# A decoder layer on one core: rotating queries and keys in tiles of matching halves, joined by transfers

### What is the reference?

```python
def _rotate_half(x):
    x1, x2 = jnp.split(x, 2, axis=-1)
    return jnp.concatenate((-x2, x1), axis=-1)

q = (h @ wq + bq).reshape(b, s, H, HD).transpose(0, 2, 1, 3)     # H, HD = 16, 128
k = (h @ wk + bk).reshape(b, s, H, HD).transpose(0, 2, 1, 3)
v = (h @ wv + bv).reshape(b, s, H, HD).transpose(0, 2, 1, 3)
q = q * cos + _rotate_half(q) * sin
k = k * cos + _rotate_half(k) * sin
scores = jnp.einsum('bhqd,bhkd->bhqk', q, k) / math.sqrt(HD)
scores = jnp.where(causal[None, None], scores, jnp.finfo(jnp.float32).min)
probs = jax.nn.softmax(scores.astype(jnp.float32), axis=-1).astype(q.dtype)
out = jnp.einsum('bhqk,bhkd->bhqd', probs, v)
out = out.transpose(0, 2, 1, 3).reshape(b, s, H * HD)
return out @ wo + bo
```

### Which lines change?

The chunks of query and key weights are written so that the low 64 features of query and key come out of one projection and the high 64 of both out of the other. The biases and the sines are laid out to match. VectorE then rotates both with full-height operations: two products with the sines, two with the cosines, one subtraction, one addition. The results are in tiles with queries on partitions 0 to 63 and keys on 64 to 127, and four transfers per head, each of 64 partitions, put them together into the query and key tiles that the scores read. SyncE's queue issues them between the chunk loads. GpSimd rotates no more. In batches 0 to 2 the low half of a head's output is now made by VectorE with one operation, as it was in the last batch; the subtracting matmul and ScalarE's second operation go.

```diff
+def last_use(chunk):
+    kind, i, s = chunk
+    return {"v": G2 * i + G2 - 2, "qk": 2 * i, "wo": s + 2 if s < STEPS - 1 else s}.get(kind, STEPS)
...
+            def raw_part(m, i, n):
+                raw = raw_at(m)
+                if CHUNKS[mine[m]][0] != "qk":
+                    return raw[:, CH // n * i:CH // n * (i + 1)]
+                z, j = divmod(i, n // 2)
+                k = 2 * KC // (n // 2)
+                return raw.rearrange("p (h c z d) -> p z h c d", c=2, z=2, d=P // 2)[:, z, k * j:k * (j + 1)]
...
+                    def rope_move(h):
+                        for i in range(2):
+                            sp.wait_ge(s_["a_free"], a_pos["qk", h, i] + 1)
+                            if h >= 2 and i == 0:
+                                sp.wait_ge(s_["b_full"], 2 * (h - 1))
+                            for w in range(2):
+                                half = P // 2
+                                sp.dma_start(qr[half * i:half * (i + 1), h % 2, w],
+                                             rp[half * w:half * (w + 1), i]).then_inc(s_["rope_q"], 16)
...
-                        for n in range(PRE, CHUNK_AT["w1", 2]):
+                        for n in range(PRE, NRING):
                             load_chunk(n)
+                        for s in range(STEPS):
+                            if s < H2:
+                                rope_move(s)
+                            for n in range(NRING, CHUNK_AT["w1", 2]):
+                                if last_use(CHUNKS[n - NRING]) == s:
+                                    load_chunk(n)
...
                     def scores(h):
-                        if by_pool:
-                            pe.wait_ge(s_["rope_f"], len(by_pool) * (h + 1))
-                        for w in by_dve:
-                            pe.wait_ge(s_["a_free"], a_pos["qk", h, w] + 1)
+                        pe.wait_ge(s_["rope_q"], 64 * (h + 1))
...
-                    def subtract_hi(h):
-                        pe.wait_ge(s_["o_hi"], h + 1)
-                        nc.tensor.matmul(PS[:, 7], negb, op_at(h // G2)[:, 0, h % G2], start=False, stop=True,
-                                         skip_group_check=True).then_inc(s_["o_rest"], 1)
...
-                            if s >= 3 and scan_beside:
-                                act.wait_ge(s_["o_rest"], h + 1)
-                                nc.scalar.activation(op_at(h // G2)[:, 1, h % G2], PS[:, 7], ACT.Identity,
-                                                     bias=col("bv2", h)).then_inc(s_["o_lo"], 1)
...
-                    def rope_in(s, w):
+                    def rope(s):
+                        srcs = [PS[:, a_bank[Af.n + i]] for i in range(2)]
+                        bias = [bqk[:, i, s:s + 1] for i in range(2)]
+                        if s:
+                            dve.wait_ge(s_["a_free"], a_pos["qk", s - 1, 1] + 1)
+                        for i in range(2):
+                            dve.wait_ge(s_["a_full"], Af.n + i + 1)
+                            nc.vector.scalar_tensor_tensor(sines[1 - i], srcs[i], bias[i], ropet[:, 1], ALU.add,
                                                            ALU.mult).then_inc(*own.one())
+                        for i in range(2):
+                            nc.vector.scalar_tensor_tensor(srcs[i], srcs[i], bias[i], ropet[:, 0], ALU.add,
                                                            ALU.mult).then_inc(*own.one())
                             dve.wait_ge(*own.now())
+                            if s and i == 0:
+                                dve.wait_ge(s_["rope_q"], 64 * s)
+                            nc.vector.tensor_tensor(rp[:, i], srcs[i], sines[i],
+                                                    ALU.add if i else ALU.subtract).then_inc(*Af.one())
...
-                            if s >= 3 and not scan_beside:
+                            if s >= 3:
                                 out_lo(s - 3)
                             for i in units:
                                 scan(i)
```

More of the change, by code:

```diff
@@ L187 @@
 NUNIT = NU * DS
-POOL_ROPE = ()
 SCAN_BESIDE = [[]] + [list(range(NU * _s, NU * (_s + 1))) for _s in range(DS)]
@@ L211 @@
 q_part q_rest q_parts m_parts ones pv1 on_hi on_lo z_silu gated cx_hi cx_lo pad_zero conv_done
-u_done sp_log delta_done du_done da_done bx_done prod_done y_acc rope_in rope_f rope_hi
+u_done sp_log delta_done du_done da_done bx_done prod_done y_acc rope_q rope_hi
 rope_lo nmax2 exp2 sum_inv p_norm o_hi o_lo router_in router_exp comb hm_hi hm_lo x_added dve_own
-pe_split pe_lo neg_ident o_rest act_own m_full g_free gelu y_free w_full w_free x2_out x2_in
+pe_split pe_lo neg_ident act_own m_full g_free gelu y_free w_full w_free x2_out x2_in
 """.split()
@@ L252, in build @@
         causb = sb("causb", [P, P], BF16)
+        bqk = sb("bqk", [P, 2, H2])
         par = sb("par", [P, NPAR])
@@ L372, in halves @@
             return a.rearrange("p (a n) -> p a n", a=2)
-        rother = (halves(rtmp), halves(turned_in))
+        sines = (rtmp, turned_in)
         pf_off = ((0, P, 3 * P, 6 * P), (more0 + 3 * P, 14 * P, more0, 10 * P))
@@ L444, in run, with pair_part, as_part @@
             dl_out, du_out = (mem_first.dl, mem_first.du) if alone else (mem_later.dl, mem_later.du)
+            def raw_part(m, i, n):
[5 more added lines that the diff above has]
+                return raw.rearrange("p (h c z d) -> p z h c d", c=2, z=2, d=P // 2)[:, z, k * j:k * (j + 1)]
+            def pair_part(m, half, i, n):
+                to = pair[:, m % NPAIR, half]
+                if CHUNKS[mine[m]][0] != "qk":
+                    return to[:, CH // n * i:CH // n * (i + 1)]
+                z, j = divmod(i, n // 2)
+                k = 2 * KC // (n // 2)
+                return to.rearrange("p (h z c d) -> p z h c d", c=2, z=2, d=P // 2)[:, z, k * j:k * (j + 1)]
+            def as_part(m, a):
+                return a if CHUNKS[mine[m]][0] != "qk" else a.rearrange("p (h c d) -> p h c d", c=2, d=P // 2)
             mine = list(range(NCH_ALONE)) if alone else list(range(NCH_ALONE, NCH)) if first else []
             fxt = ht if alone or first else htx
-            by_pool = POOL_ROPE if scan_beside else (0, 1)
-            by_dve = [w for w in range(2) if w not in by_pool]
             spa = spa_alone if alone else spa_later
@@ L939, in _ @@
                                 project_qk(s + 1, 0 if wos else 1)
-                            if s >= 3 and scan_beside:
-                                subtract_hi(s - 3)
                             if turning:
@@ L979, in split @@
                             for q in range(KC):
-                                n, c = KC * m + q, slice(D * q, D * (q + 1))
+                                n = KC * m + q
                                 if n >= len(SPLIT_BANKS):
                                     pe.wait_ge(s_["pe_lo"], n + 1 - len(SPLIT_BANKS))
-                                nc.tensor.matmul(split_bank(n), identf[:], raw_at(m)[:, c], start=True, stop=False)
-                                nc.tensor.matmul(split_bank(n), negb, pair[:, m % NPAIR, 0, c], start=False,
+                                nc.tensor.matmul(as_part(m, split_bank(n)), identf[:], raw_part(m, q, KC), start=True, stop=False)
+                                nc.tensor.matmul(as_part(m, split_bank(n)), negb, pair_part(m, 0, q, KC), start=False,
                                                  stop=True).then_inc(s_["pe_split"], 1)
@@ L1220, in chunk_hi @@
                             act.wait_ge(s_[f"pair_out{m % NPAIR}"], 16 * (m // NPAIR))
-                        nc.scalar.activation(pair[:, m % NPAIR, 0], raw_at(m), ACT.Copy).then_inc(s_["ch_hi"], 1)
+                        if CHUNKS[mine[m]][0] == "qk":
+                            nc.scalar.activation(pair_part(m, 0, 0, 2), raw_part(m, 0, 2), ACT.Copy).then_inc(*own.one())
+                            nc.scalar.activation(pair_part(m, 0, 1, 2), raw_part(m, 1, 2), ACT.Copy).then_inc(s_["ch_hi"], 1)
+                        else:
+                            nc.scalar.activation(pair[:, m % NPAIR, 0], raw_at(m), ACT.Copy).then_inc(s_["ch_hi"], 1)
                         if m:
@@ L1231, in chunk_lo @@
                             act.wait_ge(s_["pe_split"], n + 1)
-                            nc.scalar.activation(pair[:, m % NPAIR, 1, D * q:D * (q + 1)], split_bank(n),
+                            nc.scalar.activation(pair_part(m, 1, q, KC), as_part(m, split_bank(n)),
                                                  ACT.Copy).then_inc(s_["pe_lo"], 1)
@@ L1358, in _ @@
                         nc.scalar.activation(causb[:], causf, ACT.Copy).then_inc(*own.one())
-                        nc.scalar.activation(ropet[:], ropet[:], ACT.Copy, scale=SCALE2 ** 0.5).then_inc(*own.one())
+                        nc.scalar.activation(ropet[:, 0], ropet[:, 0], ACT.Copy, scale=SCALE2 ** 0.5).then_inc(*own.one())
+                        half = P // 2
```

(24 more changed lines are left out.)

### Where does the old version spend its time?

How to read it: one execution, slowest core, us unless ns; L and a number is a source line. 1 busy time by engine, 2 the same in 40 slices (tenths; PEclk the granted TensorE clock), 3 DMA queues, 4 the chain that set the end, 5 groups by cost and what they waited for, 6 DMA issues and landing times. The chain is left out here.

```text
span 2676.9 us, 28385 instructions
## 1 busy us (share of the span) xinstructions
PE 2225.4 (83%) x9976; PEld 999.0 (37%) x9976; DVE 1842.8 (69%) x2613; ACT 1322.8 (49%) x2269; POOL 1056.9 (39%) x500
## 2 busy tenths in 40 slices
PE   3467566799978888899987888899987888899989
PEld 1222112355543223445543223345543223455544
DVE  5678885899974654899974663899974663544431
ACT  6445554565552555565552455465552455243431
POOL 2677871476632011376633011376643011211121
PEclk7777768899998999899998999899998999899989
DMA  5585521422214102322215102222215002211111
GB/s 203 175 224 198 184 72 32 176 81 95 95 53 84 45 17 79 119 95 86 87 59 98 44 9 84 100 98 95 95 56 105 33 13 87 91 48 64 63 60 64
DMA packets 74366, 238.48 MB, mean 89 GB/s; under 512 B 10912, under 2 KB 27808, under 8 KB 55024
## 3 DMA queue, kind: packets, MB, share of 16 engines
q1 hardware_dynamic: 48880, 152.76, 19.0%
q10 hardware_dynamic: 25344, 83.90, 9.4%
HBM read 190.35 MB, written 41.68 MB: 87 GB/s over the span
## 5 line engine op out<-in xcount | busy, mean ns | idle before, releaser
L2142 DVE TENSOR_REDUCE nm<-PS 128x1 f32<-128x512 f32 x512 | 333.1, 681 | 201.7 <-PE PS L1024 200.4
L1622 POOL TENSOR_TENSOR ys<-ys,region 128x1024 f32<-128x1024 f32 x128 | 340.6, 2662 | 256.0 <-DVE region L1843 256.0
L1633 POOL TENSOR_TENSOR region<-region 128x1024 f32<-128x1024 f32 x128 | 375.5, 2935 | 70.9 <-DVE region L1825 33.2
L1516 ACT ACTIVATE region<-PS 128x1024 f32<-128x1024 f32 x256 | 257.9, 1022 | 234.8 <-PE PS L1035 230.7
L414 PE MATMUL PS<-ht,pair 128*128 128x512 bf16 x768 | 302.9, 394 | 76.5 <-PEq L431 25.5
L415 PE MATMUL PS<-ht,pair 128*128 128x512 bf16 x768 | 301.6, 393 | 0.0
L416 PE MATMUL PS<-ht,pair 128*128 128x512 bf16 x768 | 301.0, 392 | 0.0
L1024 PE MATMUL PS<-region 96*128 96x512 bf16 x512 | 215.2, 428 | 84.5 <-DVE nm L2142 82.3
L1839 DVE TENSOR_TENSOR_SCAN region<-region 128x1024 f32<-128x1024 f32 x96 | 273.7, 2851 | 0.7 <-POOL region L1633 0.7
L1035 PE MATMUL PS<-region 99*128 99x512 bf16 x512 | 204.9, 421 | 38.3 <-ACT region L1516 36.7
L1293 ACT ACTIVATE region<-PS 128x512 f32<-128x512 f32 (+1 forms) x192 | 100.8, 525 | 224.6 <-PE PS L783 219.1
(11 more groups left out here) (230 smaller groups left out, 4185.7 us busy)
## 6 DMA issues: line engine op xcount, KB each, us to landing
pair<-pair_d SPq DMA_DIRECT2D x96, 1024.0 KB, 4.9
region<-xd_d ACTq DMA_DIRECT2D x128, 256.0 KB, 3.4
pair<-chunks ACTq DMA_DIRECT2D x24, 1024.0 KB, 7.4
pair_d<-pair ACTq DMA_DIRECT2D x24, 1024.0 KB, 4.8
region<-stk_d SPq DMA_DIRECT2D x120, 128.0 KB, 5.5
stk_d<-region SPq DMA_DIRECT2D x20, 384.0 KB, 2.9
xt<-x SPq DMA_DIRECT2D x4, 1024.0 KB, 6.3
x_d<-xt SPq DMA_DIRECT2D x4, 1024.0 KB, 4.4
```

Source lines behind the costliest of these rows:

```text
L1516: nc.scalar.activation(pt1[:, n % 2, q - 1:q + 1], src, ACT.Exp, scale=SCALE1).then_inc(*Bf.one())
L1622: nc.gpsimd.tensor_tensor(y, y, mem.bx[:, i % 2], ALU.add).then_inc(s_["y_acc"], 1)
L1633: nc.gpsimd.tensor_tensor(mem.bx[:, i % 2], mem.du[:, NE * u:NE * (u + 1)], mem.bb[:, s % 2].unsqueeze(1).to_broadcast([P, NE, S]), ALU.mu ...
L2142: nc.vector.tensor_reduce(nm1[:, c % 2, i:i + 1], src, AX.X, ALU.max, negate=True).then_inc(*Af.one())
```

### How long did it take before?

| | |
|---|---|
| measured time, median of 3 | 2682.27 us (2680.32 to 2683.39) |
| profiled execution | 2678.82 us, its span 2676.9 us |
| TensorE (PE) busy | 2225.4 us, 83% |
| VectorE (DVE) busy | 1842.8 us, 69% |
| ScalarE (ACT) busy | 1322.8 us, 49% |
| GpSimd (POOL) busy | 1056.9 us, 39% |
| mean granted TensorE clock | 0.905 |
| transfer of 128 KB (stk_d), issue to landing | 5.5 us, median |
| transfer of a 1 MB chunk (pair_d), issue to landing | 4.9 us, median |
| bytes moved by transfers | 238.48 MB |

### Did it help?

The edit hardly moved the run time (-0.21%).

The changed kernel takes 2679.84 us, median of 20 runs (2675.47 to 2682.32), against 2684.95 us (2678.58 to 2692.02) for the kernel before in as many runs: ratio 0.9979, 95% interval 0.9972 to 0.9987. That is 5 us of the 24 us that were forecast.

The account below looks back on a forecast made before the run. With the scan beside the attention, TensorE and VectorE were both taken as nearly full, VectorE mostly setting the pace. 2682 - 24 + 1 = about 2659 us, range 2638 to 2679 us.

Parts of the forecast that it names:

- Two half-height products fewer, 1.53 us a step: VectorE's rotation of query and key, batches 0 to 2: one full-height product replaces two half-height ones each, saving 1.53 us a step.
- VectorE mostly sets the pace: Attention with the scan beside it, batches 0 to 2: VectorE has almost no gap in a 17.0 us step.
- TensorE loses the 61.6 us that it stood before the subtracting matmul, so it can follow: Batches 0 to 2: 48 subtracting matmuls and 61.6 us of standing before 45 of them go, so TensorE keeps up.
- A wait of 0.3 us on average for the high half: VectorE's new wait for ScalarE's high half before the low half, 1.35 us in the step read, taken as 0.3 us.
- about 0.5 us x 48 steps = 24 us: Batches 0 to 2: net 0.77 us less a step, less the wait, leaves about 0.5 us over 48 steps.
- The transfers should be hidden: Joining the halves: a 128 KB transfer takes some 5.5 us; rotation ends near 650.5 us, scores need it near 663 us.
- the queue behind 1 MB loads: A head's four transfers queue behind weight loads, scores wait: 64 heads at 0.6 us cost 38 us, about 2696 us; slower 0.08.
- The last batch gains nothing: Batch without a scan: runs at TensorE's pace and trades GpSimd's addition for transfers, so nothing gained.
- Regrouping the weights costs a microsecond or two: Splitting the weights with halves regrouped: a few small ScalarE instructions once, a microsecond or two.

### Why was the prediction wrong?

The forecast was 2659 us, 24 us less; the change brought 5 us less, 2679.84 against 2684.95 us (ratio 0.9979, 0.9972 to 0.9987). The main cause: the change is two changes, and the second eats most of the first. The rotation by halves with its transfers, alone, took 2650.49 us (0.9877, 32.8 us less than the kernel before that ran beside it). Moving the low half of a head's output to VectorE as well costs some 28 us of that, and the greater part of it at one place: at the end of each of the three attentions with a scan beside them, two low halves wait for ScalarE ahead of the next batch's layer norm in VectorE's order. With only those two instructions per batch put later, one behind the norm's statistics and one behind its rows, the kernel took 2658.85 us (0.9925), 21.9 us less than the kernel before that ran beside it, where the changed kernel had gained 5.1 us. That 2658.85 us is so near the forecast is chance: it is another kernel, and the forecast's terms were not those measured.

- **Two half-height products fewer, 1.53 us a step.** Right as a saving of work. The two sine products of a step took 1.40 us in all where four half-height ones took 3.06 us. A half-height operation of 512 columns had taken 0.75 us, a full-height one 0.76 us: between these two heights the number of partitions made no difference. The Trainium skill, "VectorE: DVE Perf Modes", section "Why `tensor_reduce` can't reduce along partition axis", says that each of the 128 lanes is a pipeline of its own along the free dimension; the trace agrees, with 0.75 us for 64x512 and 0.75 us for 128x512.
- **VectorE mostly sets the pace.** Right for some steps and wrong for others. With the rotation alone the sixteen heads of a batch went from 236 to 225 us, 11 us for about 25 us of VectorE's time (16 steps of 1.53 us). The gain lies in a few steps, such as those behind the third and the seventh head (in batch 1 19.3 to 15.4 us and 22.6 to 19.0 us). Steady steps went from 16.4 to 16.2 us in the changed kernel, which is one matmul of 0.22 us, and 16.2 us is also what they take in the batch without a scan: there TensorE sets the pace.
- **TensorE loses the 61.6 us that it stood before the subtracting matmul, so it can follow.** The number was read wrongly: 35.6 us of it were waits of the 48 weight loads and 25.9 us waits of the 48 matmuls themselves, largely at the same moments, so TensorE stood for 25.9 us. Nor was that time a gain. With the low half moved and the old rotation kept, the kernel took 2740.42 us (1.0206): the waits on the subtracting matmul went, and VectorE, busy 238.1 of 248 us, made TensorE wait for the rotation.
- **A wait of 0.3 us on average for the high half; about 0.5 us x 48 steps = 24 us.** This is the step that failed: it priced every step as the same step, and gave the last two of a batch no price of their own. Apart from those two the waits before the low half came to 5.0 us a batch over 14 heads, 0.36 us on average, and lay in steps that last no longer than in the batch without a scan. The two at the end, 0.88 and 2.37 us in each of the three batches, stood ahead of the normalisation that TensorE needs next. Its rows started 2.3 us later in batch 1 (3.1 and 2.2 us in the others). TensorE idled 6.40 us there in place of 0.94 us, part of it because it was done sooner with the attention; in the 24 us behind, its granted clock was 0.87 where it had been 1.00, and matmuls of 0.38 us took 0.63 us. The stretches between the attentions grew by 5.0, 7.4 and 7.0 us, 19.4 us in all; with the two instructions placed later all but 0.1 us of it is gone. The 2.3 us had grown to 5.6 us by the end of the last addition to the hidden state (45.4 and 51.0 us behind the last scores). That the clock made these 3.3 us is read from the matmuls' durations and was not tested apart. The Trainium skill, "TensorE: Matmul & The Clock Gate", section "What's actually happening", says that a clock gate follows how busy TensorE has been recently; by that rule, the trace agrees, a longer idle stretch is paid again behind it.
- **The same sum within the heads.** 22.8 us were gained there, which looks like the 24 us, but by luck. The forecast credited the rotation with 1.53 us a step, 73 us, and charged the low half 0.76 and 0.3 us a step, 51 us. Measured over the heads of the three batches, the rotation alone gained 33.3 us and the low half cost 10.5 us. Both terms were more than twice too large, as TensorE sets the pace of many steps, and the errors nearly cancelled.
- **The transfers should be hidden.** Right. They took 2.8 us, median of 256, against the 5.5 us that were allowed, and TensorE waited for one of them once, for 0.4 us. So the way to a slower kernel that was named, the queue behind 1 MB loads, did not come about; the way that took the gain was not named.
- **The last batch gains nothing.** Right: 219.8 us for its heads before and after.
- **Regrouping the weights costs a microsecond or two.** Not contradicted. The first scores came 5.8 us later in the profiled execution, but at 505.2, 506.8 and 507.7 us in other kernels with the same start, and at 503.6 and 505.9 us in two with the old one. With the regrouping done in the input's layout the time was 2678.28 us (0.9985), which can't be told from 0.9979.

What stays open: how the loss within the heads (225 us with TensorE's low half, 229 us with VectorE's, some 10 us over three batches) splits between the 0.75 us of work and the wait. It wasn't tried. The traces show where it lies: 3.1 to 3.6 us a batch in the one step behind the seventh head (19.0 against 22.6 us in batch 1), where TensorE (line 421, a matmul) waits for the last operation of the rotation (line 1905):

```profile
1204.78 0.38 PE L421 MATMUL PS<-pair,region 128*128 128x512 bf16 x1 [1.98 <-DVE region L1905]
```

### What carries over to other kernels?

Price a move of work onto another engine at the ends of a pipeline apart from its steady steps: in the steady steps its wait may fall into idle time, and in the last ones it stands ahead of whatever comes next in that engine's order. Where a change has two parts on the same engine, take them one at a time; here the two were worth -33 us and +28 us. A wait that an engine shows (25.9 us before one matmul) is worth something only if that engine sets the pace of the step in which it waits.

### What did the runs show of the hardware?

- A VectorE operation out of PSUM with 64 partitions and 512 columns took as long as one with 128 partitions: 0.75 us both.
- Transfers of 128 KB between partitions of SBUF, 64 rows of 2 KB, landed in 2.8 us, median (2.2 to 5.1 us), about half the 5.3 us that transfers of the same size from DRAM (stk_d) took in the same kernel. With 33.6 MB more of them in all (238.48 to 272.04 MB) and the low half left on TensorE and ScalarE, the stretches between the attentions took 370.7, 372.2 and 358.2 us, against 372.8, 371.5 and 357.6 us before.
- On a VectorE busy 229 of 236 us, 0.75 us more in each of 16 steps lengthened the sixteen heads by 12 us, which is the added work itself with nothing hidden; the same instruction cost 3.5 us over sixteen heads once the rotation had been shortened.
